# Cross-attention and FFN in eight blocks: the order of work in the first two steps

## The diff under test

In the setup, ScalarE copies the first queries without first copying Wo, whose copy moves behind the first exponential; the weight pieces are copied in the loop over units and behind the attention's high half. TensorE does both first scores before the selection products, and four calls of `keep_warm` (two matmul instructions each in the trace) go. The denominators of the first two banks are inverted by one instruction. In the first step's end the normalisation of the next block, its transposition and its queries come later; the queries are split around the transposition of the second normalisation. The second step begins with three FFN groups in place of two, and part of the first FFN output product is done between its last units. GpSimd makes the first values ahead of Wo's low half.

```diff
--- before.py
+++ after.py
@@ -59,7 +59,9 @@
 X2B_UNITS = (0, 1, 2, 3)
 
 
-WARM_CTX, WARM_SCORES, WARM_ATT, WARM_ROWS = 11, 4, 16, 5
+WARM_CTX, WARM_ATT, WARM_ROWS = 11, 16, 8
+
+UNIT_PIECES = 5
 
 FIRST_VALUES = (5, 6)
 FIRST_SPARE = (1, 3)
@@ -197,7 +199,6 @@
         w2_pieces = [(w2_raw[:, c:c + 2, :], w2[:, HI, c:c + 2, :], w2[:, LO, c:c + 2, :], w2_loaded)
                      for c in range(0, FC, 2)]
         pieces = w1_pieces + w2_pieces
-        EARLY_PIECES = len(pieces) - UNITS // 2
 
         ROWS_AFTER = 2
 
@@ -293,8 +294,8 @@
                         if t == NT - 1:
                             tr.then_inc(done, 1)
 
-            def queries(first=False):
-                for m in range(KC):
+            def queries(first=False, parts=range(KC)):
+                for m in parts:
                     for b in (HI, LO):
                         for c in range(KC):
                             if first and m == 0:
@@ -400,32 +401,53 @@
                         eng.wait_ge(e_done, UNITS)
                     values_product(g, 0, True)
                     values_product(g, 1, True).then_inc(pv_ps, 1)
-                transpose_rows(xn, xn_done, xnT_ps, 1)
-                keep_warm(WARM_ATT, s_ps[:, 2, :])
+                keep_warm(WARM_ATT, t_ps[:, 1, :])
                 eng.wait_ge(w_lo_pool, 1)
                 output_half(0, 0, True)
                 output_half(0, 1, True)
+                transpose_rows(xn, xn_done, xnT_ps, 1)
+                keep_warm(WARM_ROWS, s_ps[:, 3, :])
                 eng.wait_ge(xnT_lo, 4)
-                queries()
-                keep_warm(WARM_ROWS, t_ps[:, 1, :])
+                queries(parts=(0,))
                 transpose_rows(xn2, xn2_done, x2nT_ps, 0)
+                queries(parts=(1,))
+
+            def unit(i, k):
+
+                eng.wait_ge(sub_done, 8 * i + k + 1)
+                if k >= 1:
+                    eng.wait_ge(e_done, 8 * i + k)
+                transpose_unit(k)
+
+            def second_units():
+
+                eng.wait_ge(w_lo_pool, 1 + len(w1_pieces))
+                ffn_in(0, 0, False)
+                ffn_in(0, 1, False)
+                scores_0(1)
+                ffn_in(0, 2)
+                scores_1(1)
+                for k in range(UNITS):
+                    unit(1, k)
+                    if k + 3 < FC:
+                        ffn_in(0, k + 3)
+                    elif k == UNITS - 3:
+                        eng.wait_ge(w_lo_pool, 1 + len(pieces))
+                        eng.wait_ge(hf_done, FC - 1)
+                        eng.wait_ge(h_lo, 3)
+                        ffn_out_part(0, 0, 3)
+                    elif k == UNITS - 2:
+                        eng.wait_ge(h_lo, 6)
+                        ffn_out_part(0, 3, 6)
 
             def step(i, more, second=False):
 
                 if second:
-                    eng.wait_ge(w_lo_pool, 1 + len(pieces))
-                if second:
-                    ffn_in(i - 1, 0, False)
-                    scores_0(i)
-                    ffn_in(i - 1, 1, False)
-                    scores_1(i)
-                for k in range(UNITS):
-                    if not second or k >= 2:
+                    second_units()
+                else:
+                    for k in range(UNITS):
                         ffn_in(i - 1, k)
-                    eng.wait_ge(sub_done, 8 * i + k + 1)
-                    if k >= 1:
-                        eng.wait_ge(e_done, 8 * i + k)
-                    transpose_unit(k)
+                        unit(i, k)
 
                 eng.wait_ge(v_ready, i + 1)
                 for g in range(VB):
@@ -436,7 +458,10 @@
                     if more and g == ROWS_AFTER:
                         transpose_rows(xn, xn_done, xnT_ps, i + 1)
                 eng.wait_ge(h_lo, 8 * i)
-                ffn_out(0)
+                if second:
+                    ffn_out_part(0, 6, FC).then_inc(y_ps, 1)
+                else:
+                    ffn_out(0)
                 if more:
                     ffn_out(1)
                     eng.wait_ge(xnT_lo, 2 * (i + 2))
@@ -503,14 +528,13 @@
                                             start=(c == 0), stop=(c == KC - 1))
             last.then_inc(setup_pe, 1)
             scores_0(0)
+            scores_1(0)
             eng.wait_ge(setup_pool, SEL_MADE)
             eng.wait_ge(v_made, 1)
             for c in range(PC):
                 last = nc.tensor.matmul(g_ps[:, 0, c * NB * DH:(c + 1) * NB * DH], sel[:, c * P:(c + 1) * P],
                                         v_f[:, :, :].rearrange("k b d -> k (b d)"), start=True, stop=True)
             last.then_inc(setup_pe, 1)
-            scores_1(0)
-            keep_warm(WARM_SCORES, t_ps[:, 0, :])
 
             first_step()
             step(1, True, True)
@@ -575,36 +599,49 @@
                 eng.wait_ge(log_done, 8 * i + 2 * (g + 1))
                 nc.scalar.activation(rden[bank, g // 2, :], rden[bank, g // 2, :], ACT.Exp, scale=-1.0).then_inc(inv_done, 1)
 
+            def both_inverses(hf):
+
+                eng.wait_ge(log_done, 4 * (hf + 1))
+                nc.scalar.activation(rden[:, hf, :], rden[:, hf, :], ACT.Exp, scale=-1.0).then_inc(inv_done, 2)
+
             def first_step():
 
                 for k in range(UNITS):
                     exponential(0, k, True)
-                    if k < len(pieces) - EARLY_PIECES:
-                        weight_high(EARLY_PIECES + k)
+                    if k == 0:
+                        eng.wait_ge(wo_loaded, 16)
+                        nc.scalar.activation(wo[:, HI, :, :], wo_raw[:, :, :], ACT.Copy).then_inc(w_hi, 1)
+                    elif k <= UNIT_PIECES:
+                        weight_high(k - 1)
                     if k == FIRST_VALUES[-1]:
                         denominators_log(0, 0, True)
-                denominators_inverse(0, 0)
+                denominators_log(0, 1, True)
+                both_inverses(0)
                 inv_std(0, 1)
-                for g in range(1, VB):
+                for g in range(2, VB):
                     denominators_log(0, g, True)
                     denominators_inverse(0, g)
                 att_high(0, 0)
                 att_high(0, 1)
+                for k in range(UNIT_PIECES, len(pieces)):
+                    weight_high(k)
                 rows_high(xnT, xnT_ps, xnT_hi, 1)
+                inv_std(1, 0)
+                rows_high(x2nT, x2nT_ps, x2nT_hi, 0)
                 query_high(1, 0)
-                inv_std(1, 0)
                 query_high(1, 1)
-                rows_high(x2nT, x2nT_ps, x2nT_hi, 0)
 
             def step(i, more, second=False):
 
+                if second:
+                    for k in range(3):
+                        hidden(0, k)
                 for k in range(UNITS):
-                    if second and k == 0:
-                        hidden(0, 0)
-                        hidden(0, 1)
                     exponential(i, k)
-                    if not second or k >= 2:
+                    if not second:
                         hidden(i - 1, k)
+                    elif k + 3 < FC:
+                        hidden(0, k + 3)
                 if more:
                     inv_std(0, i + 1)
                 for g in range(VB):
@@ -645,17 +682,12 @@
             eng.wait_ge(setup_pe, 2)
             nc.scalar.activation(k_rep[:, HI, :].bitcast(F32R), s_ps[:, 0, 0:NB * KEYS], ACT.Identity,
                                  bias=bk_sb[:, :]).then_inc(setup_act, 1)
-            eng.wait_ge(wo_loaded, 16)
-            nc.scalar.activation(wo[:, HI, :, :], wo_raw[:, :, :], ACT.Copy).then_inc(w_hi, 1)
             eng.wait_ge(bias_loaded, 32)
             query_high(0, 0)
             query_high(0, 1)
             eng.wait_ge(setup_pe, 4)
             nc.scalar.activation(v_rows[:, :, :, :].rearrange("p c b d -> p (c b d)"),
                                  g_ps[:, 0, 0:PC * NB * DH], ACT.Copy).then_inc(v_made, 1)
-            for k in range(EARLY_PIECES):
-                weight_high(k)
-
             first_step()
             eng.wait_ge(ffn_bias_loaded, 32)
             step(1, True, True)
@@ -766,21 +798,18 @@
                 stats(0, x_sb, 1, range(NT))
                 eng.wait_ge(stats_done[0], 8)
                 moments(0, 1)
-                attention(0, 0, True)
-                normed(0, xn, x_sb, xn_done, 1)
-                for g in range(1, VB):
+                for g in range(VB):
                     attention(0, g, True)
                 att_low(0, 0)
                 att_low(0, 1)
-                rows_low(xnT, xnT_hi, xnT_lo, 1)
+                normed(0, xn, x_sb, xn_done, 1)
                 for tp in range(2):
                     residual(0, tp, block_out(tp, True))
                 residual_moments(0)
-                query_low(1, (0,))
+                rows_low(xnT, xnT_hi, xnT_lo, 1)
                 normed(1, xn2, x2, xn2_done, 0)
-                query_low(1, (1,))
```

(9 more changed lines are left out.)

## The computation

```python
x = x + attention(layernorm(x), ctx, ctx)   # 16 heads of 16, 77 keys per batch row, one K and one V head for all
x = x + relu(layernorm(x) @ W1 + b1) @ W2 + b2
# x: (4, 1024, 256) f32, ctx: (4, 77, 256), Wq and Wo: 256 x 256, Wk and Wv: 256 x 16,
# W1: 256 x 1024, W2: 1024 x 256; softmax over the keys, scores scaled by 1/sqrt(16)
```

## Baseline

| | |
|---|---|
| median of 3 runs | 402.9 us (402.26 to 402.99) |
| profiled execution, its own time | 402.94 us |
| its span in the trace | 401.2 us |
| TensorE matmul busy | 390.0 us (97%) |
| VectorE busy | 290.1 us (72%) |
| ScalarE busy | 233.8 us (58%) |
| GpSimd busy | 160.4 us (40%) |
| chain that ended last | TensorE 85%, VectorE 7%, ScalarE 4% |

### One profiled run, no edit

One profiled execution on the slowest core, in us unless ns is written; L12 is line 12 of the kernel. 1 busy time (PEld: TensorE's weight loads), 2 busy tenths in 40 slices (PEclk: granted clock), 3 DMA queues, 4 the chain that ended last, 5 costly groups with the idle time before them and its releaser, 6 DMA issues.

```text
span 401.2 us, 7036 instructions
## 1 busy us (share of the span) xinstructions
PE 390.0 (97%) x2510; PEld 317.0 (79%) x2510; DVE 290.1 (72%) x567; ACT 233.8 (58%) x400; POOL 160.4 (40%) x170
## 2 busy tenths in 40 slices
PE   7789989999999999999999999999999999999997
PEld 7774868679984998769985898849986799849887
DVE  5677998498965897488965898578974988636541
ACT  4467565783469446793368544693367743692460
POOL 3590246620385026730385124840286213830210
PEclk9889999999999999999999999999999999999999
DMA  4900010000200011000200002000200000000101
GB/s 123 302 5 2 2 52 2 1 2 26 81 0 2 28 37 42 0 0 26 78 0 0 15 11 78 0 0 26 78 0 0 0 26 26 2 1 2 52 2 52
DMA packets 13303, 11.85 MB, mean 30 GB/s; under 512 B 2739, under 2 KB 13031, under 8 KB 13287
## 3 DMA queue, kind: packets, MB, share of 16 engines
q1 hardware_dynamic: 12743, 11.60, 9.0%
q10 hardware_dynamic: 544, 0.03, 0.1%
HBM read 7.44 MB, written 4.19 MB: 29 GB/s over the span
## 4 chain that ended last, share of the span: by engine, by line
PE 85%; DVE 7%; ACT 4%; SPq 2%; DMA 1%; issue 1%; DVEq 0%
PE g_ps L331 21%; PE g_ps L283 18%; PE s_ps L380 11%; PE t_ps L370 8%; PE s_ps L314 8%; PE t_ps L283 5%; PE s_ps L305 4%; PE t_ps L291 3%; PE s_ps L283 3%; DVE att L741 2%; ACT rden L571 1%; DMA wo_raw<-in_L_xattn_Wo_dram 1%; DVE s_sub L733 1%; DVE smax L729 1%; DVE qT L706 1%
## 5 line engine op out<-in xcount | busy, mean ns | idle before, releaser
L331 PE MATMUL g_ps<-x2nT,w 128*128 128x512 f32 x384 | 98.9, 395 | 0.7 <-ACT x2nT L543 0.7
L906 POOL TENSOR_TENSOR hT<-h_f,hT 128x512 fp32r<-128x512 f32 x56 | 72.0, 1286 | 53.9 <-ACT h_f L558 52.8
L564 ACT ACTIVATE pT<-t_ps 128x640 f32<-128x640 f32 x62 | 43.8, 706 | 70.4 <-PE t_ps L370 69.9
L283 PEld LDWEIGHTS g_ps<-w,hT 128*128 128x128 f32 x648 | 75.9, 188 | 6.2 <-issue 5.7
L331 PEld LDWEIGHTS g_ps<-x2nT,w 128*128 128x128 f32 x384 | 68.6, 188 | 13.6 <-ACT h_f L558 1.4
L283 PE MATMUL g_ps<-w,hT 128*128 128x256 f32 x648 | 78.0, 278 | 0.0
L729 DVE TENSOR_REDUCE smax<-s_ps 128x8 f32<-128x616 f32 x64 | 50.9, 796 | 25.2 <-PE s_ps L314 24.6
L878 POOL TENSOR_TENSOR xb<-x_sb,bo_bc 128x1024 f32<-128x1024 f32 x8 | 19.0, 2380 | 93.9 <-DVE xn L693 93.9
L733 DVE TENSOR_TENSOR s_sub<-s_ps,smax 128x616 f32<-128x616 f32 x64 | 51.2, 800 | 5.6
L380 PE MATMUL s_ps<-pT,v_cur 128*64 128x512 f32 x240 | 54.5, 598 | 0.0
L314 PE MATMUL s_ps<-k_cur,qT 128*128 128x308 f32 x256 | 52.1, 326 | 2.2 <-DVE qT L706 2.2
(11 more groups left out here) (96 smaller groups left out, 436.9 us busy)
## 6 DMA issues: line engine op xcount, KB each, us to landing
x_sb<-in_x_dram SPq DMA_DIRECT2D x7, 512.0 KB, 3.6
out_dram<-x2b SPq DMA_DIRECT2D x14, 256.0 KB, 2.1
w_raw<-in_L_ffn_W_dram SPq DMA_DIRECT2D x2, 1024.0 KB, 8.3
x_sb<-in_x_dram SPq DMA_DIRECT2D x2, 256.0 KB, 3.1
out_dram<-x2b SPq DMA_DIRECT2D x4, 128.0 KB, 1.7
ctx_sb<-in_ctx_dram SPq DMA_DIRECT2D x1, 308.0 KB
wq_raw<-in_L_xattn_Wq_dram SPq DMA_DIRECT2D x1, 256.0 KB, 4.6
wo_raw<-in_L_xattn_Wo_dram SPq DMA_DIRECT2D x1, 256.0 KB, 4.9
```

Of the source, the lines that this page charges most:

```text
L283: last = nc.tensor.matmul(o, lhs(a, s), rhs(b, s), start=(j == 0), stop=(j == n - 1))
L331: last = nc.tensor.matmul(g_ps[:, k % 2, :], w1[:, a, c, k * P:(k + 1) * P], x2nT[:, b, c, :], start=(a == b == c == 0), stop=(b == LO and ...
L564: nc.scalar.activation(pT[:, hf, :, t * P:(t + 1) * P], subT(first, k).rearrange("p (c t) -> p c t", t=P), ACT.Exp, scale=SCALE).then_inc( ...
L906: nc.gpsimd.tensor_tensor(hT[:, LO, k, :], h_f[:, k % 2, :], f(hT[:, HI, k, :]), ALU.subtract).then_inc(h_lo, 1)
```

## On the chip

Change in run time: +1.2%.

The changed kernel takes 407.53 us (median of 4, 405.58 to 408.84), the kernel before 402.58 us in the same comparison: a ratio of 1.0122, 95% interval 1.0077 to 1.0167. It is slower by about 5 us, where 3.4 us less had been forecast. The profiled execution of the changed kernel is the fastest of its four (405.58 us, span 403.9 us against 401.2); the executions differ in the clock granted to TensorE, which matters in the first experiment.

The account below looks back on a forecast made before the run. TensorE was taken to set the pace from about 60 us, so only its idle or idle-like time before that could be won. 4.1 us from the opening minus 0.7 in the middle gave 3.4 us: 399.5 us, range 397.6 to 401.6.

Parts of the forecast that it names:

- the sum: Whole kernel: 4.1 us won in the opening minus 0.7 us lost in the middle, 3.4 us net, giving 399.5 us.
- The opening: Up to VectorE's third maximum: it comes near 19.8 in place of 23.87 us, a win of about 4.1 us.
- its own two parts: Opening: query copies 1 to 2.2 us sooner; second unit's scores not behind the selection, and no warming, 1.9 us more.
- The middle: First step's end: output products 0.7 us forward, lost again; next maximum back 1.6 us, gap mostly filled; 0.7 us net charged.
- The 0.7 us: Middle: one inverse for two banks and the later normalisation bring the first output products about 0.7 us forward.
- The forecast's way to a slower kernel: First step: no warming, TensorE at 1.2 GHz, 0.6 us more per unit; late query copies idle it 1.6 us; about 404.5 us.
- the chance given to a slower kernel: Whole kernel: the prediction gave 0.07 to slower, beside 0.84 to faster and 0.09 to same.

Follow-up runs that it names:

- the first experiment: The changed kernel run once more with nothing edited: 408.3 us, ratio to the kernel before 1.0134 (1.0073 to 1.0196).

## Review

### Why the prediction was wrong

**The main cause: a collision of VectorE with GpSimd that the sum left out.** The change moves the normalisation of the next block behind the attention products, and three of ScalarE's weight copies to the same place. GpSimd makes a low half from each copy as soon as it is there. So three VectorE instructions on 128x4 numbers, on the chain to the queries, met three GpSimd subtractions of 1.26 us and took 1.28, 1.23 and 1.19 us in place of 0.16: 3.2 us. TensorE then stood idle for 2.25 us before the queries (1.17 us without the collision), part of that stretch ran at 1.2 GHz (granted clock 0.88), and the delay grew to 4.65 us between the first output products and the second step's first maximum. With nothing changed but the place of GpSimd's three subtractions, the three instructions took 0.16 us again, and the kernel came to 0.9992 (0.9964 to 1.0020) of the time before, from 1.0134 (1.0073 to 1.0196). Between executions of like granted clock that is 4.6 to 4.7 us; the forecast's sum has no term for it.

The Trainium skill states the rule in "SBUF — State Buffer", section "Who interferes with whom": a VectorE instruction with two SBUF inputs contends with a GpSimd instruction that reads SBUF, and, as the page puts it for VectorE's two-port modes, whichever issues first holds the shared ports for its whole instruction while the other waits. The trace agrees: each of the three reads both operands from SBUF (the first reads one tile twice) and ends within 0.1 us behind a GpSimd subtraction. That the ports are what they share is the page's word; the runs show the wait and that it goes when GpSimd is quiet. VectorE's query halves, which read one of their operands from PSUM, ran beside GpSimd's 2.36 us addition in the changed kernel:

```profile
12.78 3.09 DVE L738 SCALAR_TENSOR_TENSOR qT<-s_ps,bq_sb,qT 64x512 fp32r<-64x512 f32 x4 [1.33 <-ACT qT L572]
...
12.86 2.36 POOL L907 TENSOR_TENSOR xb<-x_sb,bo_bc 128x1024 f32<-128x1024 f32 x1
```

They took 3.09 us for four, 0.77 each, and the same 3.09 us at 56.89 us, where GpSimd was idle; so running beside GpSimd is not enough by itself.

**The opening: right in mechanism, and its size depends on the clock.** The forecast had the third maximum 4.1 us early, the upper end of its own two parts (1 to 2.2 us from the earlier query copies, 1.9 us from the scores and the warming). The copies came 1.74 us sooner (11.99 in place of 13.73 us). The maximum was 4.75 us early in an execution in which TensorE kept 2.4 GHz from 13.2 to 22 us (granted clock 1.00), and 2.26 us early in one of the same program in which it did not (0.67). The forecast had read the clock before (0.69) but its sum has no price for an opening in which it falls again; that the first profile came out near 4.1 is luck in this. With the opening alone the kernel took 401.04 us, 0.9944 (0.9919 to 0.9970) of the time before; its profiled execution had 0.70 there, won 2.87 us and brought 1.7 us of them to the end of the span. Two of its ten executions kept the high clock throughout and took 398.49 and 398.84 us: there the win does reach the end.

**The middle: too small also without the collision.** The forecast had the first output products 0.7 us further ahead, the second step's first maximum fall back 1.6 us, and 0.7 us net as the price. The 0.7 us did not come: from the third maximum to the output products it is 21.76 us after and 21.73 us before, since the first attention product waits 2.04 us longer for the inverse of two banks, and the normalisation that went away gives 2.01 us back. The maximum falls back 2.07 us without the collision (14.49 against 12.42 us from the output products on), and for the reason forecast: it starts 0.04 us behind the last of the late query halves. The third FFN group did fill TensorE meanwhile, but this only moves idle time (3.1 us in all up to the output projection, with two groups or three): without the collision the kernel took 401.41 us with the old units of the second step and 402.12 us with the new, both indistinguishable from the kernel before.

**The forecast's way to a slower kernel** was a TensorE left at 1.2 GHz through the first step's loop for want of warming matmuls, and idle for 1.6 us behind the late query copies. Neither happened. The kernel before, with its warming matmuls, was granted 0.69 in 13.2 to 21.96 us, the changed one 1.00 or 0.67, and in 21.96 to 34 us the changed one had 1.00 or 0.96, against 0.94 before. Where the query copies come late, TensorE idles for 0.18 us ahead of the third FFN group. So the chance given to a slower kernel stood on another mechanism than the one that made it slower.

**The sum as measured.** In the profiled execution in which the opening fell to 1.2 GHz the span is 5.5 us longer (406.7 against 401.2). It won 2.26 us up to the third maximum and lost 0.26 us from there to the first output products (43.60 us). From those to the second step's first maximum (62.82 us) it lost 6.80 us (19.22 against 12.42): 4.73 for the collision and the slower clock that went with it (19.22 to 14.49 when it is taken away) and 2.07 for the new order. Behind that maximum it lost 0.70 us. With the opening alone, where the second step is that of the kernel before, the same stretch also lost 0.67 us, so the 0.70 is not charged to the new units, and its cause is open. These are differences between single profiles.

### What to carry to other kernels

Before moving a VectorE instruction or a producer for GpSimd, look up in the timeline what the other engine does at the new place: an instruction of 0.16 us with two SBUF inputs can cost the whole of a 1.26 us GpSimd instruction, and three in a chain cost three of them. Such a wait shows as a longer instruction and not as idle time, so compare the longest and the median duration of one line (1276 ns against 164 here) and not only the idle column. A win at the start can be lost further on to the same change: here 4.72 of 4.75 us were still there at the first output products, and all of it was gone at the next step. And compare executions of like granted clock before taking a difference of a few us for the worth of an edit.

### What the runs showed of the hardware

Of one and the same program, TensorE was granted 1.00 from 13.2 to 21.96 us in one execution and 0.67 in another, although the idle stretches ahead of it were nearly the same: 0.31 and 0.72 us before the first two groups of scores in the former, 0.51 and 0.74 us in the latter. The third maximum came 2.49 us later in the latter, all but 0.14 us of it behind the fall of the clock, and this goes with the spread of the times: 405.58 us at a mean granted clock of 0.995, 407.3 to 408.84 us at 0.987.

The collision is also in the kernel before, once: the first of the three small instructions meets a GpSimd subtraction in the second step and takes 0.91 us.

```profile
78.41 1.27 POOL L906 TENSOR_TENSOR hT<-h_f,hT 128x512 fp32r<-128x512 f32 x1 [0.66 <-ACT h_f L558]
78.78 0.91 DVE L683 SCALAR_TENSOR_TENSOR y<-rstd 128x4 f32<-128x4 f32 x1 [4.16 <-ACT rstd L538]
```

There it ends at 79.69, as GpSimd's does (79.68), and TensorE, busy 27.30 of 27.40 us from 76.4 us on, does not wait for it.
